# x loads ahead of the adapters, GpSimd constants first, bias split on GpSimd, four vector and scalar splits at other places

### What does this kernel compute?

```python
y   = x @ W + (x @ A[idx]) @ B[idx]              # x: 8 x 128 x 512, idx: 8 adapter numbers, rank 16
res = y @ W_base.T + b_base
p   = softmax(y @ W_gate.T)                      # 8 experts
top_p, top_i = top_k(p, 2); top_p /= top_p.sum() # route_w: top_p scattered to 8 columns
hw  = (y @ A_e.T) * route_w                      # e = 8 experts, rank 16
out = x + res + hw @ B_e.T
```

### What was edited?

On the SyncE queue x tiles 2 to 5 are issued right behind tiles 0 and 1 and the bias, then ffn_b and tiles 6 and 7; the wait for the adapters is gone. GpSimd issues four constants before it reads the adapter numbers, and splits the bias, which now lies on two partitions. ScalarE and VectorE split tiles 2 and 3 behind tiles 0 and 1, and split ffn_b later; the inner quarters of pair 2 and the sum SUM1 are split ahead of gate 0. GpSimd's sums of pair 3 come ahead of the adapter splits 2 and 3.

```diff
@@ -55,7 +55,7 @@
         lora_raw = sb("lora_raw", [P, NT + 1, 2 * KC * R])
         x_raw = sb("x_raw", [P, NT, KC, P])
         ffn_b_raw = sb("ffn_b_raw", [P, D])
-        bias_raw = sb("bias_raw", [1, D])
+        bias_raw = sb("bias_raw", [2, HALF])
 
 
         wt_hi = sb("wt_hi", [P, KC, D], F32R)
@@ -68,8 +68,8 @@
         x_lo = sb("x_lo", [P, NT, KC, P], F32R)
         ffn_b_hi = sb("ffn_b_hi", [P, D], F32R)
         ffn_b_lo = sb("ffn_b_lo", [P, D], F32R)
-        bias_hi = sb("bias_hi", [1, D], F32R)
-        bias_lo = sb("bias_lo", [1, D], F32R)
+        bias_hi = sb("bias_hi", [2, HALF], F32R)
+        bias_lo = sb("bias_lo", [2, HALF], F32R)
 
 
 
@@ -274,11 +274,11 @@
 
             load_x(0)
             load_x(1)
+            sp.dma_start(bias_raw[:], bias.rearrange("o (h n) -> (o h) n", h=2)).then_inc(bias_loaded, DMA)
+            for t in range(2, 6):
+                load_x(t)
             sp.dma_start(ffn_b_raw[:], ffn_b).then_inc(ffn_b_loaded, DMA)
-            sp.dma_start(bias_raw[:], bias).then_inc(bias_loaded, DMA)
-
-            sp.wait_ge(lora_loaded, NT * DMA)
-            for t in range(2, NT):
+            for t in range(6, NT):
                 load_x(t)
 
             def spread(part, n, q, loaded):
@@ -292,9 +292,9 @@
             for h in range(2):
                 for n, part_of_bias in enumerate((bias_hi, bias_lo)):
                     row = h * Q + ONES + n
-                    for cols, of in ((slice(0, HALF), slice(HALF, D)), (slice(HALF + GH, WIDE), slice(0, HALF))):
+                    for cols, of in ((slice(0, HALF), 1), (slice(HALF + GH, WIDE), 0)):
                         sp.dma_start(bw_rows[row:row + 1, h, :, cols].bitcast(F32),
-                                     part_of_bias[:, of].bitcast(F32).unsqueeze(1).broadcast_to([1, PAIRS, HALF])
+                                     part_of_bias[of:of + 1, :].bitcast(F32).unsqueeze(1).broadcast_to([1, PAIRS, HALF])
                                      ).then_inc(bias_rows_loaded, DMA)
             sp.wait_ge(cl_hi_done, KC)
             sp.dma_start(c_hi[:, X5, :, A_GH].bitcast(F32), c_hi[:, C23, :, GH_COLS].bitcast(F32)).then_inc(x5_hi_gh_moved, DMA)
@@ -322,26 +322,27 @@
             sp.wait_ge(out_stored, (NT + 1) * DMA)
 
         def gpsimd_program(pool):
+            nc.gpsimd.memset(ident[:], 0.0).then_inc(ident_zero, 1)
+            nc.gpsimd.iota(expert_id[:], pattern=[[1, E]], base=0, channel_multiplier=0,
+                           allow_small_or_imprecise_dtypes=True).then_inc(const_ready, 1)
+            nc.gpsimd.memset(xa_rows[:], 0.0).then_inc(const_ready, 1)
+            nc.gpsimd.memset(bw_rows[:, 1].bitcast(F32), 0.0).then_inc(odd_zeros, 1)
+
             _, adapters = nc.values_load_multi_w_load_instructions(
                 itok[0:1, :], engines=[mybir.EngineType.Pool], min_val=0, max_val=NA - 1)
             for b in range(NT):
                 pool.dma_start(lora_raw[:, b, :], lora[bass.ds(adapters[b], 1), :, :].rearrange("a p c -> (a p) c")).then_inc(lora_loaded, DMA)
 
-            nc.gpsimd.memset(ident[:], 0.0).then_inc(ident_zero, 1)
             pool.wait_ge(ident_zero, 1)
             nc.gpsimd.affine_select(out=ident[:], in_=ident[:], compare_op=ALU.not_equal, fill=1.0, base=0,
                                     pattern=[[-1, P]], channel_multiplier=1).then_inc(ident_ready, 1)
-            nc.gpsimd.iota(expert_id[:], pattern=[[1, E]], base=0, channel_multiplier=0,
-                           allow_small_or_imprecise_dtypes=True).then_inc(const_ready, 1)
-
-            nc.gpsimd.memset(xa_rows[:], 0.0).then_inc(const_ready, 1)
             pool.wait_ge(const_ready, 2)
             for h in range(2):
                 nc.gpsimd.memset(xa_rows[:, :, h * Q + ONES:h * Q + ROWS], 1.0).then_inc(const_ready, 1)
-            pool.wait_ge(const_ready, 4)
-            nc.gpsimd.memset(bw_rows[:, 1].bitcast(F32), 0.0).then_inc(odd_zeros, 1)
-            pool.wait_ge(odd_zeros, 1)
-            pool.wait_ge(even_zeros, 1)
+            pool.wait_ge(bias_loaded, DMA)
+            nc.gpsimd.tensor_copy(bias_hi[:], bias_raw[:]).then_inc(bias_hi_done, 1)
+            pool.wait_ge(bias_hi_done, 1)
+            nc.gpsimd.tensor_tensor(bias_lo[:], bias_raw[:], bias_hi[:].bitcast(F32), ALU.subtract).then_inc(bias_lo_done, 1)
 
             def split_la(t):
                 if t >= 2:
@@ -399,11 +400,11 @@
             split_la(1)
             sum_x(2)
             sum_x_inner(2)
+            sum_x(3)
+            sum_x_inner(3)
             split_la(2)
-            sum_x(3)
             split_la(3)
             split_la_pair(2)
-            sum_x_inner(3)
             split_la_pair(3)
             sum_u2(3)
 
@@ -428,13 +429,11 @@
 
             split_x(0)
             split_x(1)
-            act.wait_ge(bias_loaded, DMA)
-            nc.scalar.copy(bias_hi[:], bias_raw[:]).then_inc(bias_hi_done, 1)
+            split_x(2)
+            split_x(3)
             act.wait_ge(lora_loaded, NT * DMA)
             for h in range(2):
                 nc.scalar.copy(lb(lb_hi, h), raw_lb(h)).then_inc(lb_hi_done, 1)
-            act.wait_ge(ffn_b_loaded, DMA)
-            nc.scalar.copy(ffn_b_hi[:], ffn_b_raw[:]).then_inc(ffn_b_hi_done, 1)
 
             def copy_c01_raw(i):
                 act.wait_ge(cl_lo_done, i + 1)
@@ -457,12 +456,10 @@
             act.wait_ge(cr_summed, 2)
             act.wait_ge(cr_plus_i, 1)
             nc.scalar.copy(c_hi[:, X5, :, A_RIGHT], bank[5][:].rearrange("p (c n) -> p c n", c=2)).then_inc(cr_hi_done, 1)
-            split_x(2)
             copy_b22_raw()
             act.wait_ge(bw_summed, 1)
             nc.scalar.copy(bw_hi[:, HALF:], bwl_bank[:, 0:LEFT]).then_inc(bw_hi_done, 1)
             nc.scalar.copy(bw_hi[:, 0:HALF], bwr_bank[:, 0:HALF]).then_inc(bw_hi_done, 1)
-            split_x(3)
 
             def split_x_outer(q):
                 nc.scalar.copy(quarters(x_hi, q)[:, 0:4:3], quarters(x_raw, q)[:, 0:4:3]).then_inc(x_hi_done, 1)
@@ -489,6 +486,9 @@
             nc.scalar.copy(c_hi[:, X4, :, LORA_LEFT], x4_raw).then_inc(x4_hi_done, 1)
             act.wait_ge(x4_hi_done, 1)
             nc.scalar.mul(c_hi[:, X3, :, A_GH], c_hi[:, X4, :, GH_COLS].bitcast(F32), -1.0).then_inc(x3_gh_done, 1)
+            act.wait_ge(ffn_b_loaded, DMA)
+            nc.scalar.copy(ffn_b_hi[:], ffn_b_raw[:]).then_inc(ffn_b_hi_done, 1)
+            split_x_inner(2)
 
             def copy_xa_t(q):
                 act.wait_ge(t1_done, q + 1)
@@ -531,13 +531,12 @@
                 nc.scalar.copy(mix(q)[:, 2], left(2 * q)[:, A_RIGHT]).then_inc(right_a_copied, 1)
 
             copy_xa_t(0)
-            split_x_inner(2)
+            split_cs(SUM1, 2)
+            act.wait_ge(x4_lo_done, 1)
+            nc.scalar.mul(c_lo[:, X3, :, A_GH], c_lo[:, X4, :, GH_COLS].bitcast(F32), -1.0).then_inc(x3_gh_done, 1)
             prob_top(0)
             prob_top(1)
-            act.wait_ge(x4_lo_done, 1)
-            nc.scalar.mul(c_lo[:, X3, :, A_GH], c_lo[:, X4, :, GH_COLS].bitcast(F32), -1.0).then_inc(x3_gh_done, 1)
             split_hw(0)
-            split_cs(SUM1, 2)
             split_hw(1)
             split_xd(2)
 
@@ -612,13 +611,11 @@
 
             split_x(0)
             split_x(1)
-            dve.wait_ge(bias_hi_done, 1)
-            lo(bias_lo[:], bias_raw[:], bias_hi[:], bias_lo_done)
+            split_x(2)
+            split_x(3)
             for h in range(2):
                 dve.wait_ge(lb_hi_done, h + 1)
                 lo(lb(lb_lo, h), raw_lb(h), lb(lb_hi, h), lb_lo_done)
-            dve.wait_ge(ffn_b_hi_done, 1)
-            lo(ffn_b_lo[:], ffn_b_raw[:], ffn_b_hi[:], ffn_b_lo_done)
 
             def split_left(i):
                 dve.wait_ge(cl_hi_done, i + 1)
@@ -754,15 +749,17 @@
             dve.wait_ge(x4_hi_done, 1)
             lo(c_lo[:, X4, :, LORA_LEFT], x4_raw, c_hi[:, X4, :, LORA_LEFT], x4_lo_done)
             split_x_outer(2)
+            split_x_inner(2)
+            split_cs(SUM1, 1)
 
             gate(0)
             gate(1)
-            split_x_inner(2)
+            dve.wait_ge(ffn_b_hi_done, 1)
+            lo(ffn_b_lo[:], ffn_b_raw[:], ffn_b_hi[:], ffn_b_lo_done)
             split_xa(2)
             split_hw(0)
             split_xa(3)
             split_hw(1)
-            split_cs(SUM1, 1)
 
             gate(2)
             gate(3)
```

### What did one profiled run look like?

The page is one execution under the profiler, slowest core; times in us unless marked ns, Lnnn a source line. Parts: engine busy times, 40 slices in busy tenths (PEclk is TensorE's granted clock), DMA queues, the critical chain, the costliest instruction groups (busy, mean ns, idle before and its releaser), DMA issues.

```text
span 62.9 us, 1315 instructions
## 1 busy us (share of the span) xinstructions
PE 59.1 (94%) x406; PEld 57.8 (92%) x406; DVE 47.1 (75%) x138; ACT 35.9 (57%) x91; POOL 23.7 (38%) x46
## 2 busy tenths in 40 slices
PE   4979999999999999999999999999999999999950
PEld 4959999999999999999999899979999999999930
DVE  0949399961979999999869748887966695988530
ACT  1745499903399879085354378958167544177420
POOL 1000599899800599899009990000000000000400
PEclk9999999999999999999999999999999999999998
DMA  0799999810789403523233132364003500004435
GB/s 0 194 380 291 369 394 414 286 29 3 194 265 377 183 6 98 133 59 71 58 74 70 28 74 63 73 209 158 0 0 141 193 10 0 0 0 167 167 130 203
DMA packets 5528, 8.74 MB, mean 139 GB/s; under 512 B 1009, under 2 KB 2065, under 8 KB 5522
## 3 DMA queue, kind: packets, MB, share of 16 engines
q1 hardware_dynamic: 4978, 7.88, 39.2%
q0 software_dynamic: 256, 0.52, 2.5%
q10 hardware_dynamic: 288, 0.27, 1.2%
HBM read 5.26 MB, written 2.10 MB: 117 GB/s over the span
## 4 chain that ended last, share of the span: by engine, by line
PE 86%; DMA 5%; issue 2%; ACT 2%; DVE 1%
PE bank L807 21%; PE bank L809 20%; PE bank L808 20%; PE bank L815 8%; PE bank L817 6%; DMA w_raw<-fold_in 5%; PE bank L933 2%; PE bank L981 2%; PE bank L950 2%; PE bank L940 2%; PE bank L985 1%; ACT cs_hi L481 1%; PE bank L919 1%; ACT w_raw L514 1%; PE bank L996 1%
## 5 line engine op out<-in xcount | busy, mean ns | idle before, releaser
L807 PE MATMUL bank<-c_hi,x_hi 128*128 128x408 f32 (+1 forms) x40 | 13.6, 339 | 0.0
L808 PE MATMUL bank<-c_lo,x_hi 128*128 128x408 f32 (+1 forms) x40 | 13.4, 334 | 0.0
L809 PE MATMUL bank<-c_hi,x_lo 128*128 128x408 f32 (+1 forms) x40 | 13.4, 334 | 0.0
L395 POOL TENSOR_TENSOR x_raw<-x_raw 128x256 f32<-128x256 f32 x1 | 0.7, 736 | 20.8 <-DVE x_raw L702 20.8
L807 PEld LDWEIGHTS bank<-c_hi,x_hi 128*128 128x128 f32 x40 | 7.5, 188 | 0.1
L809 PEld LDWEIGHTS bank<-c_hi,x_lo 128*128 128x128 f32 x40 | 7.5, 188 | 0.0
L808 PEld LDWEIGHTS bank<-c_lo,x_hi 128*128 128x128 f32 x40 | 7.5, 188 | 0.0
L596 DVE TENSOR_TENSOR x_lo<-x_raw,x_hi 128x512 fp32r<-128x512 f32 (+1 forms) x10 | 7.4, 769 | 0.0
L503 ACT ACTIVATE top_prob<-top_val 128x1 f32<-128x1 f32 x16 | 3.8, 288 | 5.8 <-DVE top_val L735 5.7
L328 POOL DMA_DIRECT2D lora_raw<-lora x8 | 4.4, 554 | 6.6 <-issue 6.4
L807 PE MATMUL bank<-ffn_b_hi,hw_hi 128*128 128x256 f32 x16 | 4.8, 298 | 0.0
(11 more groups left out here) (137 smaller groups left out, 185.1 us busy)
## 6 DMA issues: line engine op xcount, KB each, us to landing
x_raw<-x_t SPq DMA_DIRECT2D x8, 256.0 KB, 4.1
out<-w_raw SPq DMA_DIRECT2D x7, 256.0 KB, 2.0
w_raw<-fold_in SPq DMA_DIRECT2D x4, 256.0 KB, 5.0
w_raw<-fold_in SPq DMA_DIRECT2D x3, 324.0 KB, 5.1
bw_rows<-bw_hi SPq DMA_DIRECT2D x16, 40.5 KB, 2.1
lora_raw<-lora POOLq DMA_DIRECT2D x8, 64.0 KB, 3.7
bw_rows<-bw_lo SPq DMA_DIRECT2D x8, 40.5 KB, 2.0
ffn_b_raw<-ffn_b SPq DMA_DIRECT2D x1, 256.0 KB, 6.2
```

What stands on the lines that cost most here:

```text
L807: nc.tensor.matmul(out, a_hi, b_hi, start=first, stop=False, skip_group_check=True)
L808: nc.tensor.matmul(out, a_hi, b_lo, start=False, stop=False, skip_group_check=True)
L809: return nc.tensor.matmul(out, a_lo, b_hi, start=False, stop=last, skip_group_check=True)
```

### What were the times without the change?

| what | us |
|---|---|
| median of 3 runs | 64.67 (64.12 to 65.03) |
| the profiled execution, its own time | 64.07 |
| span of the profiled execution | 62.9 |
| TensorE busy | 59.1 (94%) |
| VectorE busy | 47.1 (75%) |
| ScalarE busy | 35.9 (57%) |
| GpSimd busy | 23.7 (38%) |
| first weight load, issue to landing | 0.88 to 3.94 |
| first fold matmul starts | 3.99 |
| first gate (VectorE MAX8) starts, first T2 starts | 30.48, 32.75 |

### What did the forecast say?

TensorE was taken to bound the kernel, with 0.11 + 0.30 = 0.41 us lost between its matmuls; removing the 0.30 us and perhaps part of the 0.11 us was expected to save 0.3 us, giving 64.4 us, range 63.5 to 65.4.

### What happened to the run time?

New time over old: 1.0126, so slower.

The changed kernel takes 65.44 us (median of 19 runs, 64.92 to 66.95), the kernel before 64.67 us (19 runs, 64.01 to 66.14). The ratio is 1.0126 (95% interval 1.009 to 1.0162): slower by 1.3%, clear of noise but under 2%. Ratios are taken over fast runs alone, those within 1.5% of the fastest of their kernel, each against runs of the kernel before taken beside it, so they are not quite the quotient of the medians. The profiled executions, 64.07 us before and 64.80 us after, differ by the same 0.7 us; both lie near the fast end of their kernel's runs.

What follows compares the result with a forecast made beforehand.

Steps and rivals of the forecast that it cites:

- TensorE bounds the kernel: First matmuls to last tile: TensorE busy in nearly every slice, no matmul removed, so only losses between matmuls can be won.
- GpSimd's constants: Ahead of the adapter gathers: constants, largest 2.27 us, expected to fill 6.35 us of idling while the numbers are read.
- Sharing delays the adapters by 1 to 1.5 us: Adapter gathers: some 1.5 MB more x and ffn_b traffic at about 390 GB/s, estimated to cost 1 to 1.5 us.
- a slack of 2.5 us: Adapters' B part: split by 16.44 us, first needed at 18.94 us; DMA sharing was expected not to use this up.
- Two x splits and ffn_b's leave the stretch from 17 to 30 us: VectorE's crowded stretch: x splits of 0.7 to 0.77 us each and ffn_b's go; pair 2 inner and SUM1 come in.
- Gates 2 and 3 come 0.7 us sooner: After VectorE's crowded stretch: earlier gates should remove 0.30 us at tile 3's transpose, perhaps part of 0.11 us at tile 1's.
- The strongest way to the other side: Gathers 2.9 us later plus sharing; TensorE and first transposes wait, some 1.7 us, giving 66.4 us; slower by over 2%: 0.11.
- the 0.41 us before: Transposes of hw in the kernel before: 0.11 us lost at tile 1 plus 0.30 us at tile 3, to late gates and splits.

### Why was the prediction wrong?

The forecast was 64.4 us, 0.3 us less than before, in a range of 63.5 to 65.4. Measured were 65.44 us, ratio 1.0126 (1.009 to 1.0162).

**The main cause.** VectorE works through its queue in order, and the queue ran too late into the split of hw of tile 0, which TensorE's transpose of hw of tile 1 waits for. That transpose started 0.80 us behind the matmul ahead of it instead of 0.30. With 0.11 us at the transpose of tile 0 this is 0.61 us, by which TensorE's work grew (54.34 to 54.95 us). Two things made the queue late, and taking back either one brought the time to within noise of the kernel before.

**Late adapters.** With x loaded ahead of and among the eight gathers, the DMA engines stay 98% busy from 11.2 to 16.7 us (34% from 11.2 to 15.1 us before), and ScalarE can split the adapters at 16.67 us instead of 15.11. VectorE's work on the adapters stands behind that, and so does the rest of its queue; gate 0 came at 31.38 us instead of 30.48, the split of hw of tile 0 at 35.54 instead of 34.79. Holding the last four x tiles and ffn_b back again in the changed kernel brought it to 1.002 (0.9972 to 1.0067). Lateness can do harm alone: the kernel before, with nothing changed but the wait for the adapters taken out, took 66.0 us, ratio 1.0163 (1.0075 to 1.025). But there the adapters were 2.43 us late and not 1.56, and TensorE lost the time at another place, 1.35 us at the transpose of the adapters' rows, with the splits of x tiles 2 and 3, which the change moves away, still ahead of it in VectorE's queue.

**The split of SUM1 ahead of gate 0.** With this one split put back behind the gates, the changed kernel came to 1.0026 (0.9982 to 1.007), although the adapters were even later, 17.62 us. With both undone it came to 0.9974 (0.9937 to 1.0012) and neither transpose, of tile 0 or of tile 1, waited. In the kernel before, with punctual adapters, the two early splits alone cost nothing that can be measured: 1.0026 (0.9975 to 1.0078). There ffn_b's split does not stand between gate 1 and the split of hw, as it does in the changed kernel.

Which of the two weighs more stays open. By the traces TensorE's work in the changed kernel is 54.10 us with both undone, 54.55 with the late adapters alone, 54.72 with the early split alone and 54.95 with both; each of these is a single execution. By the timed runs each alone adds about 0.5% and both together 1.5%, within intervals of 0.4 to 0.5% to each side. With the loads held back the trace still shows 0.71 us at the transpose of tile 1, though VectorE had idled 0.53 us for TensorE shortly before and so was not late from the adapters; with SUM1's split put back as well it shows 0.18 us.

Point by point:

- *TensorE bounds the kernel, and only waits between its matmuls can move.* Right. The loss lies in two such waits.
- *GpSimd's constants, the largest of 2.27 us, run while the adapter numbers are read.* Right: they ran from 0.86 to 3.68 us, and the gathers started at 6.61 us instead of 6.92.
- *Sharing delays the adapters by 1 to 1.5 us, which a slack of 2.5 us covers.* The adapters were 1.56 us late although their gathers began 0.31 us sooner; the last gather took 5.95 us from issue to landing instead of 4.07. So sharing cost some 1.9 us, and the estimate was low: its 1.5 MB at 390 GB/s are some 3.8 us of transfers, and no reason was given for taking a third of it. But the slack was the failing step. It was taken from the end of the adapters' B split to the first matmul that reads it, and that matmul didn't wait (it started 12.98 us into TensorE's work instead of 13.02). The same in-order queue had fourteen microseconds of other work behind that split, and its last member had no slack: gate 0 started at 30.48 us, just behind the matmul at 29.90 to 30.45 us that feeds it. The slack that counts is the least one of all that stands behind the late instruction.
- *Two x splits and ffn_b's leave the stretch from 17 to 30 us, two others come in, so VectorE gains.* Counted as instructions this was three of 0.6 us out, two in. On the trace tile 2's split gave nothing, as 0.65 us of waiting for ScalarE took its place. ScalarE's copy waits for a VectorE split and the next VectorE instruction waits for that copy; tile 2's split had filled the hole. The ffn_b split went to between gate 1 and the split of hw, so it still stands ahead of the second transpose.
- *Gates 2 and 3 come 0.7 us sooner, which takes away 0.30 us at the transpose of tile 3.* Wrong in the mechanism, twice. The gates could not come sooner, for VectorE had idled 0.85 us ahead of gate 2 until TensorE was done; in the changed kernel it idled 1.44 us there. And the transpose stood 0.49 us behind its matmul before and after because it waited for the split of hw of tile 2, which was queued behind the split of SUM7, whose ScalarE copy starts only after the transpose of tile 2. Moving that one split behind the split of hw, in the kernel before, took the 0.30 us away and made the kernel faster, ratio 0.9943 (0.9903 to 0.9983). The whole gain that was forecast stood on this step, and none of it came.
- *The strongest way to the other side: constants and sharing make the adapters late, VectorE reaches gate 0 late, the first transposes wait, 66.4 us.* The constants had no part, but the rest is what happened, by the sharing and the added split, and at a smaller size, 0.6 us instead of 1.7.

### What carries over to other kernels?

Slack of a transfer isn't the time to its first reader's deadline but the least slack of anything queued behind that reader on its engine; follow the queue to the next place where the bounding engine waits. Before counting a moved instruction as time won, look at whether it filled a wait; and before hoping that a gap closes, read which instruction releases it and what stands ahead of that one in its queue. Where late input and added work fill the same queue, either may look like the whole cause: try each alone and each undone.

### What did the runs show of the hardware?

Gathers suffer from a filled queue beside them. The eight of 64 KB took 3.7 us from issue to landing (median) before, 5.1 us in the changed kernel, where no x load waits for them, and 4.2 and 4.6 us in the two kernels with four x tiles held back; x tiles took 7.2 us instead of 4.1. The last gather suffered most: 4.07 us before, 5.95 us in the changed kernel, 6.91 us in the kernel before with only the wait removed. The Trainium skill's page "DMA: Bandwidth & Descriptors", section "Queues, rings and completion order", says that each DMA engine goes round between the queues that have work, packet by packet; the trace agrees in so far as both kinds of load got slower together while the total was 375 to 410 GB/s. That they take turns packet by packet no run here shows.

GpSimd's constants and its sequencer's reading of the adapter numbers overlap: 2.8 us of constants put ahead of the reading didn't move the first gather back, which started at 6.61 us instead of 6.92.

The busy share of TensorE hides such losses. It went from 59.1 to 59.5 us with the same 406 matmuls while 0.61 us was lost, and the list of waits named 0.46 us of that and nothing of the 0.41 us before. The Trainium skill's page "Trainium Kernel Development and Optimization", section "Performance Expectations", warns that matmul busy time is a bad metric of how near a kernel is to its roofline, since matmuls are pipelined; the trace agrees. The distances from start to start at the transposes added up to the 0.61 us by which the work grew. In the other kernels they told it to 0.15 us.

TensorE does not start at full pace in every execution. Its first matmul on split weights started anywhere between 5.85 and 7.05 us in the eight profiled executions, with the first weights issued at the same times and landed at 3.8 to 4.0 us in all. What differed is when the fold matmuls ahead of it went from 0.23 us apart to 0.12 us apart, after the same 24 warm-up matmuls from 0.90 us to 3.6 us. Five of the eight traces record when the granted clock became full, and the moment fits: 4.39, 4.47, 5.26, 5.86 and 6.69 us, with first matmuls on split weights at 5.86, 5.92, 6.26, 6.64 and 7.05 us. In the last of these all eight fold matmuls were still at least 0.22 us apart. One spacing is twice the other, as the two levels of the clock are, 1.2 and 2.4 GHz; the granted clock by stretches reads 1.00 here all the same. A late step moved the start by 1.2 us at most, which may be a good part of the spread of a microsecond and more between runs of one kernel. So a difference of half a per cent needs the starts inside the trace besides the times.
